# Two LSTM layers on one chip: where the layers' biases enter the gates

## Chip, cores and metric

One Trainium2 chip, all 8 cores, one launch. Every core runs the same program on the same data with the columns in its own order. The time is that of the slowest core, in microseconds of the device, as the median of several runs.

## What is computed

Images of 3 x 224 x 224 (2 of them) are cut into patches of 4 x 4, embedded into 128 features, and put behind a class token and ahead of 512 text rows: a sequence of 3649 rows for each of 2 batches. Then

```
h = concat([embed(x), txt])
h = h + lstm2(lstm1(layernorm(h)))     # H0 = 256, H1 = 128, masked steps carry h and c on
h = h + mixture_of_experts(layernorm(h))

step of one LSTM layer:
    z = x_t @ W + b + h @ U            # gates i, f, g, o
    c_new = sigmoid(f) * c + sigmoid(i) * tanh(g)
    h_new = sigmoid(o) * tanh(c_new)
    h, c = where(mask, new, old)       # mask: any feature of x_t != 0
```

The layernorm ahead of the LSTM has no gain and no offset, so the 128 features of a row add up to zero. The biases b0 and b1 are not zero.

## The kernel before

**Chunks and passes.** The sequence is cut into 32 chunks of L = 115 steps; with 2 batches that makes NC = 64 columns, which are all computed at once, step by step. A chunk's starting state is not known, so there are passes. The first one (`first_pass`, L53) runs layer 1 alone ("layer 0" in the title of the change; its 256 units are two halves, X and Y) in its last S = 90 steps, with one float16 product for each weight, and meanwhile embeds, normalises and transposes the input. Pass 1 (`lstms`, L610) runs X and Y over all 115 steps, from step 9 on with a high and a low float16 part of weights and states, and the second LSTM layer (Z, 128 units) from step 75 on. Pass 2 runs X, Y and Z over all 115 steps and compares the states at the ends with those it began with; it is repeated while they differ (in the profile it ran once). Then `mixture` does the experts.

**Masks.** `masked` says whether any step of any column is masked. The engines then branch (L846, L905, L1080): the branch `plain=True` is the one that this input takes. Masks enter the gates through row 0 of RHS, which is nonzero where a column is dead, with rows 0 to 2 of `bw` as the weights: row 0 holds -SAT or SAT for the forget and input gates, rows 1 and 2 hold the high and low part of the bias, and rows 1 and 2 of RHS are ones.

**A step in `lstms`.** PE: `recur` for X and Y (24 products each), then `project` of the next step for X and Y (for each of 4 gates one product of bw with RHS, three of w0 with XN), then `project` of Z (a gate: one with bw, six with w1) and its `recur` (12). That is 120 products of 128 x 64. The products are independent of the mask. ACT, in this order: tanh of Z's cell of the step before (tcZ), gates of X and Y (fio 128 wide: two gates in one activation, L865; tg and o 64 wide, L861), tanh of X's and Y's cells (L874), gates of Z. DVE, in this order: high part of Z's h (L961), whole (L965), forget X (L937), low part Z (L970), admit X (L941), forget Y, cell X (L953), admit Y, cell Y, own states of Z (L974), high, whole and low parts of X and Y, then forget, admit and cell of Z. Each engine keeps its own order, and semaphores tie them.

**The first pass.** Its work is laid out in slots s = -5 to 89. Slot s does step s of the LSTM (from 0 on) and one stage of each of several groups of two steps: embed, moments and keep_x for group s+5, normalise for s+4, transpose and high and low part of XN for s+3, count (of live rows) for s+2; there are NG = 58 groups. `x` has room for XR = 8 groups: keep_x of group 8 (L425) waits until SP's stores of group 0 to `own` (L271) have landed. POOL makes rstd (L301, L304) and sets constants. `split_high(k)` on ACT makes the high part of weight matrix k at the slots HIGH_AT; PE needs W0's and U0's (`w_high` 2) and `bw_in` before the first projection.

**SP's order of loads** (L227 to L266): the patch weights; piece 0 of the input (patches of 49 rows of partitions, and two loads of 64 rows); b0; b1; W0 (`weight(0)`, 128 rows of 4 KB); U0; piece 1; a wait for `bias_low`; two copies of the bias parts into bw; pieces 2, 3 and 4; W1; U1; small ones; and only then the stores of x, in 8 rows each.

Of the kernel before, what the change touches and what calls it, by code (L numbers as in the profile page):

```python
# [18 lines left out]
ALU = mybir.AluOpType  # L19
# [33 lines left out]
def first_pass(nc, own, ident, XN, CNT, RHS, LAT, patT, direct, wtokT, first, first_in, bias, bias_in, L, lstm_weights, bw,  # L53
# [25 lines left out]
    with ExitStack() as ctx:  # L79
# [39 lines left out]
        full.append(sb("full_u1", [P, u1.shape[2], u1.shape[3]])[:, :, :])  # L119
        biasf = sb("biasf", [1, NCOL])  # L120
        bparts = sb("bparts", [1, 2, NCOL], F16)
        zrow = sb("zrow", [P, P])
# [51 lines left out]
        masked_done = sem("masked_done")  # L174
        rhs_ones = sem("rhs_ones")

        zeroed = sem("a_zeroed")
# [42 lines left out]
        slots = range(-EMBED, S)  # L220
        HIGH_AT = (1 - EMBED, 3 - EMBED, SPLIT_AT - 2, SPLIT_AT - 1)
        assert SUM_AT + -(-SUMS // 2) < S - 1 and SPLIT_AT + len(LOWS) <= S and NG - COUNT <= S

        @block.sync
        def _(sp):
# [23 lines left out]
            piece(0)  # L249
            sp.dma_start(biasf[0:1, 0:4 * H0], b0.rearrange("(a n) -> a n", a=1)).then_inc(bias_loaded, 16)  # L250
            sp.dma_start(biasf[0:1, 4 * H0:], b1.rearrange("(a n) -> a n", a=1)).then_inc(bias_loaded, 16)
            weight(0)
            weight(1)
            piece(1)
            sp.wait_ge(bias_low, 1)
            sp.wait_ge(bw_done, 5)
            sp.dma_start(bw[1:2, :], bparts[:, 0, :]).then_inc(bw_in, 16)
            sp.dma_start(bw[2:3, :], bparts[:, 1, :]).then_inc(bw_in, 16)
            for k in range(2, len(CUTS)):
# [20 lines left out]
        def _(pool):  # L280
            pool.memset(ident[:, :], 0.0).then_inc(ident_done, 1)
            pool.wait_ge(ident_done, 1)
            pool.affine_select(out=ident[:, :], in_=ident[:, :], compare_op=ALU.not_equal, fill=1.0, base=0,
                               pattern=[[-1, P]], channel_multiplier=1).then_inc(ident_done, 1)
            a, b = CUTS[1]
            pool.memset(pat[:, a * NC:b * NC], 0.0).then_inc(pat_zero, 1)
            pool.memset(bw[:, :], 0.0).then_inc(bw_done, 1)
            pool.wait_ge(bw_done, 1)
            for base, n in ((0, H0), (4 * H0, H1)):
                pool.memset(bw[0:1, base:base + n], -SAT).then_inc(bw_done, 1)  # L290
                pool.memset(bw[0:1, base + n:base + 2 * n], SAT).then_inc(bw_done, 1)
            a, b = CUTS[2]
            pool.memset(pat[:, a * NC:b * NC], 0.0).then_inc(pat_zero, 1)
            pool.wait_ge(consts_done, 5)

            for i in range(NG):
                n = width(i)
                pool.wait_ge(mv_done, i + 1)
                if i >= 2:
# [4 lines left out]
                nc.gpsimd.tensor_tensor(rstd[0:n, i % 2:i % 2 + 1], var[0:n, i % 2:i % 2 + 1], nhalf[0:n, :], ALU.pow)\  # L304
                    .then_inc(rstd_done, 1)
                if i < 2:
                    a, b = CUTS[3 + i]
                    pool.memset(pat[:, a * NC:b * NC], 0.0).then_inc(pat_zero, 1)
                if i == 2:
                    pool.memset(zrow[:, :], 0.0).then_inc(pad_zero, 1)  # L310
                    pool.memset(LAT[:, L * OWN:], 0.0).then_inc(pad_zero, 1)
                    pool.memset(pick[:, :], 0.0).then_inc(pool_done, 1)
                    pool.wait_ge(pool_done, 1)
                    pool.memset(pick[0:1, :], 1.0).then_inc(pool_done, 1)

        @block.tensor
        def _(pe):
            pe.wait_ge(weights_in, 16)
            pe.wait_ge(ident_done, 2)
            pe.wait_ge(consts_done, 5)  # L320

# [34 lines left out]
            def count(i):  # L356
                n = width(i)
                pe.wait_ge(live_done, i + 1)
# [15 lines left out]
            for s in slots:  # L374
# [18 lines left out]
                if -1 <= s < S - 1:  # L393
                    if s == -1:
                        pe.wait_ge(bw_in, 32)
                        pe.wait_ge(w_high, 2)
                    pe.wait_ge(high_done, group(s + 1) + 1)
                    pe.wait_ge(dead_done, group(s + 1) + 1)
# [7 lines left out]
        def _(act):  # L406
            act.wait_ge(consts_done, 5)
            nc.scalar.activation(table[:, :], eps[:, :], ACT.Sigmoid)
            act.wait_ge(bias_loaded, 32)
            nc.scalar.activation(bparts[:, 0, :], biasf[:, :], ACT.Copy, scale=WSCALE).then_inc(bias_high, 1)  # L410

            def split_high(k):
                act.wait_ge(lstm_in[k], 16)
                nc.scalar.activation(pairs[k][1][:, 0, :, :], full[k], ACT.Copy, scale=WSCALE).then_inc(w_high, 1)
# [50 lines left out]
        def _(dve):  # L465
# [5 lines left out]
            nc.vector.memset(zeros, 0.0).then_inc(consts_done, 1)  # L471
            nc.vector.memset(ones[:, :], 1.0).then_inc(consts_done, 1)
            nc.vector.memset(RHS[:, :], 1.0).then_inc(rhs_ones, 1)
# [5 lines left out]
            nc.vector.scalar_tensor_tensor(out=bparts[:, 1, :], in0=biasf[:, :], scalar=WSCALE, in1=bparts[:, 0, :],  # L479
                                           op0=ALU.mult, op1=ALU.subtract).then_inc(bias_low, 1)  # L480

            def split_low(i):
# [73 lines left out]
            for s in slots:  # L556
# [15 lines left out]
                if exists(s + STATS):  # L572
                    aggregate(s + STATS)
                if 0 <= s - SPLIT_AT < len(LOWS):
                    split_low(s - SPLIT_AT)
# [10 lines left out]

    assert begun_done.num - weights_in.num + 1 == 72
    return range(weights_in.num, begun_done.num + 1)
# [21 lines left out]
def lstms(nc, used, XN, state, hist, hist1, w0, u0, w1, u1, bw, bias, RHS, CNT, masked, first, L, own_states, experts, b2s, small):  # L610
# [24 lines left out]
    with ExitStack() as ctx:  # L635
# [119 lines left out]
        def _(pe):  # L755
# [3 lines left out]

            def project(c, j):  # L760

                base, size, unit = (4 * H0, H1, 0) if c == Z else (0, H0, c * P)
                at = slice(j * NC, (j + 1) * NC)
                for g in range(4):
                    col = GATES[g] * size + unit
                    out = z(c, j)[:, g, :]
                    product(out, bw[:, base + col:base + col + P], RHS[:, at], start=g == 0)
                    for wp, mp in TERMS:
                        for k in range(2 if c == Z else 1):
                            weights, moving = (w1, hist[:, k, mp, (j + 1) % RING, :]) if c == Z else (w0, XN[:, mp, at])  # L770
                            product(out, weights[:, wp, k, col:col + P], moving)

# [12 lines left out]
            def one_pass(plain, a, exact, az, next_a, last=False):  # L785
# [4 lines left out]
                for j, t in iterations(a, az):  # L790
# [26 lines left out]
                    if j is not None and j + 1 < L:  # L817
                        project(X, j + 1)
                        project(Y, j + 1)
                    if t is not None:  # L820
                        project(Z, t)
                        wait(high_ready[Z], t - az)
# [5 lines left out]
                for c in (X, Y):  # L828
                    project(c, next_a)
                if last:  # L830
# [7 lines left out]
            def all_passes(plain):  # L838
                for c in (X, Y):
                    project(c, WARM[1][0])  # L840
                for number, (a, exact, az) in enumerate(WARM[1:], 1):
# [10 lines left out]
        def _(act):  # L852
# [907 lines left out]
```

## Time and profile before

| | us |
|---|---|
| median of 3 runs (lowest, highest) | 1472.84 (1472.68, 1473.86) |
| the profiled execution | 1471.92 |
| its span on the slowest core, 1 | 1469.8 |
| spans of the 8 cores | 1466.2 to 1469.8 |
| PE busy on core 1 (matmuls) | 1297.8, 88% |
| weight loads on PE | 1239.5, 84% |
| DVE / ACT / POOL busy | 1209.2 / 994.2 / 103.8 |

The stages on core 1: the first pass to about 270 us, pass 1 to 650, pass 2 from there to 1067, then the mixture to the end. PE is TensorE, PEld its weight loads, DVE is VectorE, ACT ScalarE, POOL GpSimd, SP SyncE, which here only issues DMAs. In a row of a timeline the first number is the start in us, the second the duration; "x8" is the number of instructions merged, and what stands in square brackets is the idle time of that engine ahead of the row and what ended it. In rows of windows, each engine has its busy time and its number of instructions, then come PE's granted clock (1.00 is full speed), the mean busy share of the 16 DMA engines, and GB/s. A row of groups ends with the busy time in all, the mean in ns of one, and idle time ahead.

### The profile page before, as it was taken

What the parts mean: (1) busy time and instruction counts of PE and PEld (TensorE: products, weight loads), DVE (VectorE), ACT (ScalarE), POOL (GpSimd) and SP (SyncE); (2) the same over time, 40 slices, a digit from 0 to 9 for tenths busy, and PEclk for the clock granted to TensorE, in tenths of its full rate; (3) what the DMA queues carried; (4) which work ended last, traced back from release to release, by engine and by line L of the source; (5) the groups of instructions that cost most, each with busy time, mean ns of one, the idle gap of its engine ahead of it and who ended that gap; (6) DMA issues with size and microseconds to landing.
All of it is one profiled execution on the core that took longest, in us unless ns stands there. A gap on an engine that the chain in (4) does not pass through costs nothing. (4 is left out here: it accounts for less than half of the span.)

```text
span 1469.8 us, 81565 instructions; the slowest of 8 cores (1466.2 to 1469.8 us)
## 1 busy us (share of the span) xinstructions
PE 1297.8 (88%) x33871; PEld 1239.5 (84%) x33871; DVE 1209.2 (82%) x6218; ACT 994.2 (68%) x4679; POOL 103.8 (7%) x238
## 2 busy tenths in 40 slices
PE   5588877588888899989999999999857999999998
PEld 4566656478888899989999999999746999999997
DVE  6599865489877788878888888888859999999998
ACT  4588865366645555545555555555449999999997
POOL 4133200000000000000000000000011111111100
PEclk9799875599999999989999999999969999999999
DMA  8200000222300000000000000000004000000000
GB/s 157 58 6 6 5 2 2 60 89 90 94 22 4 4 5 4 5 4 4 5 5 5 5 5 5 5 5 5 4 19 132 6 6 3 6 7 6 5 3 5
DMA packets 36731, 32.00 MB, mean 22 GB/s; under 512 B 3129, under 2 KB 31239, under 8 KB 36301
## 3 DMA queue, kind: packets, MB, share of 16 engines
q1 hardware_dynamic: 36350, 26.66, 7.2%
q8 instruction: 271, 4.44, 1.2%
q14 instruction: 110, 0.90, 0.2%
HBM read 25.70 MB, written 0.95 MB: 18 GB/s over the span
## 5 line engine op out<-in xcount | busy, mean ns | idle before, releaser
L758 PE MATMUL zX<-hist,u 128*128 128x64 f16 x5376 | 261.0, 194 | 39.3 <-DVE hist L961 34.2
L1423 ACT ACTIVATE hid<-pH,b1c 128x115 f32<-128x115 f32 x1024 | 274.3, 366 | 13.3 <-PE pH L1351 9.9
L758 PE MATMUL zY<-hist,u 128*128 128x64 f16 x5376 | 261.9, 193 | 0.0
L758 PEld LDWEIGHTS zX<-hist,u 128*128 128x128 f16 x5376 | 201.4, 98 | 50.1 <-DVE hist L961 44.6
L758 PEld LDWEIGHTS zY<-hist,u 128*128 128x128 f16 x5376 | 204.2, 98 | 0.0
L1600 DVE TENSOR_TENSOR hidp<-hid,hidp 128x460 f16<-128x460 f32 x256 | 161.6, 631 | 8.7 <-ACT hidp L1428 8.4
L758 PE MATMUL zZ<-hist,w 128*128 128x64 f16 x3720 | 147.6, 193 | 0.0
L758 PE MATMUL zX<-XN,w 128*128 128x64 f16 x2772 | 140.8, 194 | 3.6 <-issue 3.6
L758 PE MATMUL zY<-XN,w 128*128 128x64 f16 x2772 | 140.8, 194 | 0.0
L970 DVE TENSOR_TENSOR hist<-state,hist 128x64 f16<-128x64 f32 x599 | 132.6, 221 | 8.0 <-issue 0.3
L758 PE MATMUL zX<-RHS,bw 128*128 128x64 f16 x924 | 127.0, 194 | 10.1 <-issue 10.1
L758 PEld LDWEIGHTS zZ<-hist,w 128*128 128x128 f16 x3720 | 132.8, 98 | 0.1
L1363 PE MATMUL pO<-room,hidp 128*115 128x128 f16 x1728 | 122.5, 220 | 10.5 <-DVE moe L1610 10.5
L758 PE MATMUL zY<-RHS,bw 128*128 128x64 f16 x924 | 127.1, 194 | 0.0
L865 ACT ACTIVATE fioX<-zX 128x128 f32<-128x128 f32 x230 | 61.3, 267 | 96.3 <-PE zX L758 96.3
L758 PE MATMUL zZ<-RHS,bw 128*128 128x64 f16 x620 | 119.7, 193 | 2.9 <-DVE hist L970 2.9
L758 PEld LDWEIGHTS zX<-XN,w 128*128 128x128 f16 x2772 | 118.6, 99 | 3.8 <-issue 3.8
L1363 PEld LDWEIGHTS pO<-room,hidp 128*115 128x115 f16 x1728 | 107.0, 132 | 16.5 <-DVE moe L1610 12.5
L758 PEld LDWEIGHTS zY<-XN,w 128*128 128x128 f16 x2772 | 118.9, 99 | 0.0
L1351 PE MATMUL pH<-zTp,room 128*128 128x115 f16 x1728 | 113.0, 216 | 0.0
L874 ACT ACTIVATE tcZ<-state 128x64 f32<-128x64 f32 x155 | 40.0, 258 | 96.8 <-DVE state L953 96.8
L874 ACT ACTIVATE tcX<-state 128x64 f32<-128x64 f32 x230 | 59.3, 258 | 64.5 <-DVE state L953 58.7
(229 smaller groups left out, 3694.8 us busy)
## 6 DMA issues: line engine op xcount, KB each, us to landing
stage<-in_L_ffn_W SPq DMA_DIRECT2D x32, 512.0 KB, 4.7
own<-x SPq DMA_DIRECT2D x115, 4.0 KB
room<-in_rows SPq DMA_DIRECT2D x2, 800.0 KB
room<-in_rows SPq DMA_DIRECT2D x4, 384.0 KB
stage<-in_L_attn_W SPq DMA_DIRECT2D x2, 512.0 KB, 7.8
stage<-in_L_attn_U SPq DMA_DIRECT2D x1, 1024.0 KB, 9.5
room<-in_patches SPq DMA_DIRECT2D x1, 612.5 KB
room<-in_rows SPq DMA_DIRECT2D x4, 128.0 KB
```

Of the source, the lines that this page charges most:

```text
L758: return pe.matmul(out, weights, moving, start=start, stop=stop, skip_group_check=True)
L865: nc.scalar.activation(fio[c][:, 0:2, :], z(c, j)[:, 0:2, :], ACT.Sigmoid, scale=1 / WSCALE)\
L874: nc.scalar.activation(tc[c][:, :], cells[c], ACT.Tanh).then_inc(tanh_ready[c], 1)
L970: nc.vector.tensor_tensor(slot(c, 1, j), whole_h[c], slot(c, 0, j), ALU.subtract)\
L1351: mm = pe.matmul(pH[n % DEPTH][:, c * TT:(c + 1) * TT], expert(n)[0][:, wp, c * P:(c + 1) * P], zTp[:, u, zp, 0:TT], start=(wp + zp == 0), ...
L1363: mm = pe.matmul(pO[n % 2][0:TT, 0:P], hidp[:, n % DEPTH, hp, c, :], expert(n)[1][:, wp, c, :], start=(c + wp + hp == 0), stop=(c == HC - ...
L1423: ins = nc.scalar.activation(hid[:, n % DEPTH, c, :], pH[n % DEPTH][:, c * TT:(c + 1) * TT], ACT.Relu, bias=b1c[:, n, c:c + 1])
L1600: nc.vector.tensor_tensor(hidp[:, n % DEPTH, 1, :, :], hid[:, n % DEPTH, :, :], hidp[:, n % DEPTH, 0, :, :], ALU.subtract).then_inc(hid_lo ...
```

## The change

Layer 0 (X and Y). Since the features of a normalised row add up to zero, feature 0 can be left out if row 0 of W0 is taken from every other row: x @ W0 = sum over k > 0 of x_k (W0_k - W0_0). Row 0 of XN becomes one in its high part and zero in its low part, and row 0 of the weights becomes b0. SP loads rows 1 to 127 of W0, b0 into row 0, and W0's row 0 into rows 1 to 127 of the new tile `zeroth`, whose row 0 is zero; DVE subtracts (`differences`); POOL writes row 0 of XN, group by group (`one_row`). Layer 1 (Z). In the branch where nothing is masked, the bias is the bias operand of the gates' activations; for that, the two gates that had one activation get one each. In that branch the products of bw with RHS are left out for X, Y and Z. The first pass still has its product with bw, for the masks.

```diff
-        biasf = sb("biasf", [1, NCOL])
-        bparts = sb("bparts", [1, 2, NCOL], F16)
+        biasf = sb("biasf", [1, 4 * H1])
+        bparts = sb("bparts", [1, 2, 4 * H1], F16)
+        zeroth = sb("zeroth", [P, 4 * H0])
...
-        HIGH_AT = (1 - EMBED, 3 - EMBED, SPLIT_AT - 2, SPLIT_AT - 1)
+        HIGH_AT = (2 - EMBED, 3 - EMBED, SPLIT_AT - 2, SPLIT_AT - 1)
...
             piece(0)
-            sp.dma_start(biasf[0:1, 0:4 * H0], b0.rearrange("(a n) -> a n", a=1)).then_inc(bias_loaded, 16)
-            sp.dma_start(biasf[0:1, 4 * H0:], b1.rearrange("(a n) -> a n", a=1)).then_inc(bias_loaded, 16)
-            weight(0)
+            sp.dma_start(biasf[:, :], b1.rearrange("(a n) -> a n", a=1)).then_inc(bias_loaded, 16)
+            sp.dma_start(full[0][1:P, 0, :], W0[1:P, :]).then_inc(lstm_in[0], 16)
+            sp.dma_start(full[0][0:1, 0, :], b0.rearrange("(a n) -> a n", a=1)).then_inc(lstm_in[0], 16)
+            sp.wait_ge(zeroth_zero, 1)
+            sp.dma_start(zeroth[1:P, :], W0[0:1, :].to_broadcast([P - 1, 4 * H0])).then_inc(lstm_in[0], 16)
             weight(1)
             piece(1)
             sp.wait_ge(bias_low, 1)
             sp.wait_ge(bw_done, 5)
-            sp.dma_start(bw[1:2, :], bparts[:, 0, :]).then_inc(bw_in, 16)
-            sp.dma_start(bw[2:3, :], bparts[:, 1, :]).then_inc(bw_in, 16)
+            sp.dma_start(bw[1:2, 4 * H0:], bparts[:, 0, :]).then_inc(bw_in, 16)
+            sp.dma_start(bw[2:3, 4 * H0:], bparts[:, 1, :]).then_inc(bw_in, 16)
...
+            pool.memset(zeroth[0:1, :], 0.0).then_inc(zeroth_zero, 1)
...
+            pool.memset(ones[:, :], 1.0).then_inc(ones_done, 1)
...
+            def one_row(i):
+                pool.wait_ge(low_done, i + 1)
+                pool.memset(XN[0:1, 0, cols(i)], 1.0)
+                pool.memset(XN[0:1, 1, cols(i)], 0.0).then_inc(row_done, 1)
...
+                if i >= 2:
+                    one_row(i - 2)
...
-                    pe.wait_ge(high_done, group(s + 1) + 1)
+                    pe.wait_ge(row_done, group(s + 1) + 1)
...
             def split_high(k):
-                act.wait_ge(lstm_in[k], 16)
+                if k == 0:
+                    act.wait_ge(less_zeroth, 1)
+                else:
+                    act.wait_ge(lstm_in[k], 16)
...
+            def differences():
+                dve.wait_ge(lstm_in[0], 48)
+                nc.vector.tensor_tensor(full[0][:, 0, :], full[0][:, 0, :], zeroth[:, :], ALU.subtract)\
+                    .then_inc(less_zeroth, 1)
...
                 if exists(s + STATS):
                     aggregate(s + STATS)
+                if s == -EMBED:
+                    differences()
...
-                    product(out, bw[:, base + col:base + col + P], RHS[:, at], start=g == 0)
+                    begin = g == 0
+                    if not plain:
+                        product(out, bw[:, base + col:base + col + P], RHS[:, at], start=begin)
+                        begin = False
                     for wp, mp in TERMS:
...
-                            product(out, weights[:, wp, k, col:col + P], moving)
+                            product(out, weights[:, wp, k, col:col + P], moving, start=begin)
+                            begin = False
...
                 def gate(c, j, g, to, func):
+                    if plain and c == Z:
+                        return nc.scalar.activation(to, z(c, j)[:, g, :], func, scale=1 / WSCALE,
+                                                    bias=bias[:, 4 * c + g:4 * c + g + 1])
...
-                    nc.scalar.activation(fio[c][:, 0:2, :], z(c, j)[:, 0:2, :], ACT.Sigmoid, scale=1 / WSCALE)\
-                        .then_inc(fi_ready[c], 1)
+                    if plain and c == Z:
+                        gate(c, j, 0, fio[c][:, 0, :], ACT.Sigmoid)
+                        gate(c, j, 1, fio[c][:, 1, :], ACT.Sigmoid).then_inc(fi_ready[c], 1)
+                    else:
+                        nc.scalar.activation(fio[c][:, 0:2, :], z(c, j)[:, 0:2, :], ACT.Sigmoid, scale=1 / WSCALE)\
+                            .then_inc(fi_ready[c], 1)
```

The memset of `ones` moves from DVE to POOL, so `consts_done` is waited for up to 4 and not 5, and PE waits for `ones_done` before the first count; `bias_loaded` is waited for up to 16.

## Rows read from the trace of the kernel before

**Rows 1.** Cores: span and mean granted clock of PE.

```profile
core 1: 1469.8 us, clock 0.948
```

**Rows 2.** Window of pass 2; engines PE, PEld, DVE, ACT, POOL, then clock, DMA.

```profile
694.00:1062.00 368.00, 364.51 (x12420) 363.41 (x12416) 310.49 (x1978) 215.86 (x1245) 0.00 (x0) 1.00 0.02 5
```

**Rows 3.** Timeline of weight loads, pass 2: X's recurrence begins, twice.

```profile
852.96 0.30 PEld L758 LDWEIGHTS zX<-hist,u 128*128 128x128 f16 x8
...
856.46 0.30 PEld L758 LDWEIGHTS zX<-hist,u 128*128 128x128 f16 x8
```

**Rows 4.** Timeline of DVE, one step of pass 2.

```profile
854.67 0.23 DVE L961 TENSOR_TENSOR hist<-fioZ,tcZ 128x64 f16<-128x64 f32 x1 [0.39 <-ACT tcZ L874]
...
856.49 0.23 DVE L961 TENSOR_TENSOR hist<-fioY,tcY 128x64 f16<-128x64 f32 x1
...
857.17 0.22 DVE L937 TENSOR_TENSOR fcZ<-fioZ,state 128x64 f32<-128x64 f32 x1
...
857.55 0.23 DVE L953 TENSOR_TENSOR state<-fcZ,igZ 128x64 f32<-128x64 f32 x1
858.17 0.23 DVE L961 TENSOR_TENSOR hist<-fioZ,tcZ 128x64 f16<-128x64 f32 x1 [0.39 <-ACT tcZ L874]
```

**Rows 5.** Timeline of ACT in the same step.

```profile
856.13 0.26 ACT L874 ACTIVATE tcY<-state 128x64 f32<-128x64 f32 x1
856.69 0.28 ACT L865 ACTIVATE fioZ<-zZ 128x128 f32<-128x128 f32 x1 [0.30 <-PE zZ L758]
856.86 0.22 ACT L861 ACTIVATE tgZ<-zZ 128x64 f32<-128x64 f32 x1
856.97 0.23 ACT L861 ACTIVATE fioZ<-zZ 128x64 f32<-128x64 f32 x1
```

**Rows 6.** Timeline of DVE over the last steps of pass 1.

```profile
638.93 0.23 DVE L961 TENSOR_TENSOR hist<-fioX,tcX 128x64 f16<-128x64 f32 x1
...
642.43 0.23 DVE L961 TENSOR_TENSOR hist<-fioX,tcX 128x64 f16<-128x64 f32 x1
```

**Rows 7.** Timeline of weight loads, pass 1 without Z.

```profile
502.97 0.29 PEld L758 LDWEIGHTS zX<-hist,u 128*128 128x128 f16 x8 [0.57 <-DVE hist L961]
```

**Rows 8.** Timeline of SP: issues of DMAs (duration of the issue, not of the transfer).

```profile
4.24 0.36 SPq L247 DMA_DIRECT2D stage<-in_L_attn_W  x1
...
12.32 0.59 SPq L257 DMA_DIRECT2D bw<-bparts  x1
...
17.39 8.84 SPq L241 DMA_DIRECT2D room<-in_rows  x1
26.27 7.47 SPq L237 DMA_DIRECT2D room<-in_patches  x1
...
42.79 17.44 SPq L271 DMA_DIRECT2D own<-x  x25
```

**Rows 9.** Timeline of ACT: keep_x of group 8.

```profile
49.26 0.27 ACT L425 COPY x<-pE 128x128 f32<-128x128 f32 x1 [15.68 <-DMA own<-x]
```

**Rows 10.** Groups by line: busy us in all, mean ns of one, idle ahead.

```profile
L1423 ACT ACTIVATE hid<-pH,b1c 128x115 f32<-128x115 f32 x1024 | 274.3, 366 | 13.3 <-PE pH L1351 9.9 <-DVE hidp L1600 2.0
...
L865 ACT ACTIVATE fioZ<-zZ 128x128 f32<-128x128 f32 x155 | 43.1, 278 | 48.1 <-PE zZ L758 48.0
...
L1034 DVE TENSOR_TENSOR near<-shifted,begun 128x384 f32<-128x384 f32 x1 | 0.6, 553 | 0.0
```

**Rows 11.** Window of the first pass; the fifth engine is POOL.

```profile
60.00:100.00 40.00, 32.34 (x621) 27.92 (x621) 36.75 (x227) 34.72 (x195) 12.23 (x32) 1.00 0.02 7
```

**Rows 12.** Windows: DMA share and GB/s are the last two columns.

```profile
10.00:12.00 2.00, 1.34 (x5) 0.93 (x4) 1.97 (x2) 1.22 (x2) 0.00 (x0) 1.00 1.01 322
13.00:16.00 3.00, 0.00 (x0) 0.00 (x0) 2.27 (x2) 0.00 (x0) 2.92 (x3) 1.00 0.47 84
46.20:46.80 0.60, 0.00 (x0) 0.00 (x0) 0.00 (x0) 0.00 (x0) 0.00 (x0) 0.50 0.46 168
370.40:371.90 1.50, 1.50 (x56) 1.49 (x53) 1.30 (x6) 0.71 (x4) 0.00 (x0) 1.00 0.68 264
```

More of the change, by code:

```diff
@@ L175, in first_pass @@
         rhs_ones = sem("rhs_ones")
+        ones_done = sem("ones_done")
+        zeroth_zero = sem("zeroth_zero")
+        less_zeroth = sem("less_zeroth")
+        row_done = sem("row_done")
         zeroed = sem("a_zeroed")
@@ L291, in _ @@
                 pool.memset(bw[0:1, base + n:base + 2 * n], SAT).then_inc(bw_done, 1)
+            pool.memset(ones[:, :], 1.0).then_inc(ones_done, 1)
             a, b = CUTS[2]
             pool.memset(pat[:, a * NC:b * NC], 0.0).then_inc(pat_zero, 1)
-            pool.wait_ge(consts_done, 5)
+            pool.wait_ge(consts_done, 4)
+            def one_row(i):
+                pool.wait_ge(low_done, i + 1)
+                pool.memset(XN[0:1, 0, cols(i)], 1.0)
+                pool.memset(XN[0:1, 1, cols(i)], 0.0).then_inc(row_done, 1)
             for i in range(NG):
@@ L314, in _ @@
                     pool.memset(pick[0:1, :], 1.0).then_inc(pool_done, 1)
+            one_row(NG - 2)
+            one_row(NG - 1)
         @block.tensor
@@ L319, in _ @@
             pe.wait_ge(ident_done, 2)
-            pe.wait_ge(consts_done, 5)
+            pe.wait_ge(consts_done, 4)
             def product(out, weights, moving, start=False, stop=False):
@@ L357, in count @@
                 n = width(i)
+                if i == 0:
+                    pe.wait_ge(ones_done, 1)
                 pe.wait_ge(live_done, i + 1)
@@ L406, in _ @@
         def _(act):
-            act.wait_ge(consts_done, 5)
+            act.wait_ge(consts_done, 4)
             nc.scalar.activation(table[:, :], eps[:, :], ACT.Sigmoid)
-            act.wait_ge(bias_loaded, 32)
+            act.wait_ge(bias_loaded, 16)
             nc.scalar.activation(bparts[:, 0, :], biasf[:, :], ACT.Copy, scale=WSCALE).then_inc(bias_high, 1)
             def split_high(k):
-                act.wait_ge(lstm_in[k], 16)
+                if k == 0:
+                    act.wait_ge(less_zeroth, 1)
+                else:
+                    act.wait_ge(lstm_in[k], 16)
                 nc.scalar.activation(pairs[k][1][:, 0, :, :], full[k], ACT.Copy, scale=WSCALE).then_inc(w_high, 1)
@@ L471, in _ @@
             nc.vector.memset(zeros, 0.0).then_inc(consts_done, 1)
-            nc.vector.memset(ones[:, :], 1.0).then_inc(consts_done, 1)
             nc.vector.memset(RHS[:, :], 1.0).then_inc(rhs_ones, 1)
@@ L585, in _ @@
             dve.wait_ge(begun_done, 2)
-    assert begun_done.num - weights_in.num + 1 == 72
+    assert begun_done.num - weights_in.num + 1 == 76
     return range(weights_in.num, begun_done.num + 1)
@@ L758, in product, with project @@
                 return pe.matmul(out, weights, moving, start=start, stop=stop, skip_group_check=True)
-            def project(c, j):
+            def project(c, j, plain):
                 base, size, unit = (4 * H0, H1, 0) if c == Z else (0, H0, c * P)
@@ L817, in one_pass @@
                     if j is not None and j + 1 < L:
-                        project(X, j + 1)
-                        project(Y, j + 1)
+                        project(X, j + 1, plain)
+                        project(Y, j + 1, plain)
                     if t is not None:
-                        project(Z, t)
+                        project(Z, t, plain)
                         wait(high_ready[Z], t - az)
@@ L828, in one_pass @@
                 for c in (X, Y):
-                    project(c, next_a)
+                    project(c, next_a, plain)
                 if last:
@@ L839, in all_passes @@
                 for c in (X, Y):
-                    project(c, WARM[1][0])
+                    project(c, WARM[1][0], plain)
                 for number, (a, exact, az) in enumerate(WARM[1:], 1):
```

## The prediction

> **What bounds the kernel now.** I read the spans and clocks of the cores first [rows 1]: core 1 is the slowest with 1469.8 us, and the execution around it took 1471.9 us, so 2.1 us lie outside the span; the median of the three runs is 1472.84, 0.9 us above this execution. Sums below are made against 1471.9 and then moved up by 0.9.
>
> Then the windows by stage [rows 2]. In the second pass (694 to 1062 us) PE is busy for 364.5 of 368 us. PE looks like the bound, and the bias products are PE's work. To see whether the end of a time step really hangs on PE, I read one step of pass 2 engine by engine. PE begins unit X's recurrence at 852.96 and again at 856.46 [rows 3]: 120 products in 3.50 us, 29.2 ns each. Now DVE [rows 4] with ACT [rows 5]. Layer 1's h is written at 854.67 and again at 858.17, also 3.50 us later, and every piece between follows at once on another of DVE or ACT: from h of Z on, eight issues in DVE's order to Y's new cell; ACT's tanh of it at 856.13; Y's h at 856.49; three more issues and layer 1's first product at 857.17 and new cell at 857.55; and the tanh of that gives the h at 858.17 (0.62 us). No wait for a PE result lies in this ring. PE's results come early: the gates of Z are started at 856.69 and used at 857.17. So two rings of the same length run side by side. Which is the longer one is seen where PE is relieved: at the end of pass 1 the last step projects nothing for X and Y, 32 products (0.93 us) fewer, and still the h of X comes at 638.93 and 642.43, 3.50 us apart [rows 6]. The ring of DVE and ACT holds the pace. In the stretch of pass 1 without layer 1, PE sits idle for 0.57 us before each recurrence, waiting for X's h [rows 7]; the projection is done by then.
>
> The third place is the start. The DMA queue issues loads from 1 us on, one issue lasts 8.8 us and another 7.5 us, as what is ahead of them has not drained, and the first stores of x leave only at 42.79 [rows 8]. ACT waits 15.68 us, until 49.26, for the store of group 0 before it may reuse its place in the ring of x [rows 9]. PE, DVE and all else stop with it. So the end of the DMA backlog is on the path, one for one.
>
> **The change, part by part.** *Bias products.* Per step the plain branch drops 4 products for X, 4 for Y and 4 for Z: 8 x 231 + 4 x 155 = 2468, at 29.2 ns 72 us of PE time. On the path: nothing in the stretch without layer 1 (the idle 0.57 becomes 0.80 us), and nothing in the steps with it, as the ring above has no PE in it. PE's slack grows from about nothing to 0.35 us a step. What can vanish is PE's own irregularity, at most the 3.5 us that rows 2 leave idle in pass 2; I take -1, bounds 0 and -3.5.
>
> *Layer 1's gates.* One activation over two gates becomes two, and all four take a bias operand: 155 steps. Activations of 64 columns start 0.10 us apart [rows 5]. The trace has no such pair with and without a bias; the nearest are hid with one, 115 columns in 366 ns, and fioZ without, 128 columns in 278 ns [rows 10]. So a bias costs about 90 ns in duration, and I allow as much in spacing. Z's second gate then starts 0.2 us after the first and is ready by about 0.6; tanh gate by 0.8. PE finishes Z 0.35 us earlier, so the gates can start right behind tcY (at about 856.3 in rows 5), and are ready by 857.1, where DVE wants them at 857.17 and 857.30. Covered, narrowly. At the two ends of a pass nothing covers it: there fcZ follows fioZ directly; +0.25 each, **+0.5**.
>
> *Row 0 of the input.* 58 groups get two memsets of one row on POOL, behind rstd of a later group; POOL is busy for 12 of 40 us there [rows 11], a memset of one row is short, and row_done of a group is due slots later. Nothing waits: 0. The ones go to POOL, the bias parts shrink to a third (a gain at the start), differences() adds one DVE operation of 1024 columns, estimated from L1034's 384 columns in 0.55 us [rows 10] at 1.5 us, and split_high(0) moves one slot on. All of that comes ahead of ACT's stop at 33.6 us, and is covered by it.
>
> *The loads.* Here the change decides. W0, 128 rows of 4 KB in one load, becomes 127 rows; b0 goes to row 0; and W0's row 0 is sent to 127 rows of zeroth: 2 x 127 x 4096 bytes = 1.040 MB in two loads. How many of the 16 DMA engines work on a load is seen in the DMA columns [rows 12]. With 128-row loads under way (10 to 12 us) the share is 1.01, all 16. At 46.2 to 46.8 what is left is mostly the last load of patches, which has 49 rows (issued at 26.27 in rows 8): the share is 0.46, seven engines of 16. Sixteen divides 128, and seven is the largest number to 16 that divides 49. 127 is prime: nothing divides it but one. So I take it that **each 127-row load runs on one engine**, and as the 49-row loads leave nine engines idle, none helps it. One engine's speed: in the best stretch, 264 GB/s at a share of 0.68, that is 24.2 GB/s an engine; with all engines busy 322 / 16.1 = 20.0. At 24.2 the two loads take 43.0 us, against 1.4 us for this engine's sixteenth of W0 now. The Trainium skill, DMA: Bandwidth & Descriptors, section on why a DMA increments its semaphore by 16, names the case: the count is the largest number up to 16 that divides the outer dimension, 127 partitions give one engine, and it is the lowest-numbered one; by that rule, the trace agrees with its 0.46. The same page's Specifications put one engine at about 27 GiB/s (29 GB/s); an estimate by that page is 35.9 us for the two loads instead of 43.0, and a time of 1503; I stay with the row.
>
> This engine is one of the seven that the 49-row loads use, if the lowest are taken each time. Those seven drain last, and all later loads and the stores of x queue behind on it. So the stop of ACT ends later by 43.0 - 1.4, less the engine's gaps that the new work fills: the share is only 0.47 over 13 to 16 us, while SP stood in wait of bias_low, whose work on b0 is gone. I take 3 us. **+38.6**: ACT goes on at 88 instead of 49.3 us. DVE meanwhile waits in differences() until about 6 + 43 = 49 us (W0 is issued at 4.24 now [rows 8], and I give its data 2 us to begin), and the work from there to the stop takes 21 us as it does now (from 12.32 [rows 8], when DVE is done with the bias parts, to 33.58, which is 49.26 less 15.68), to 72; so the store, not W0, still ends last.
>
> Sum: 38.6 + 0.5 - 1 = +38.1; 1471.9 + 38.1 + 0.9 = 1510.9, and the answer is **1510**.
>
> **Rivals.** *The loads spread.* If a 127-row load is split unevenly over the 16 engines, it adds 0.52 MB at the 322 GB/s of rows 12, 1.6 us, into the gap at 13 to 16: 1472 to 1474. Against it: the share of 0.46. Chance 0.06.
>
> *Another engine.* If the 127 rows land on an engine outside the seven, the stores are not behind them and DVE's wait decides: 49 + 1.5 + 21 = 72 us instead of 49.3, **1495**. Chance 0.06; it is the low part of the range.
>
> *PE is the bound after all.* Then 12 products less give 0.35 us in each of 155 steps, -54 us, which outweighs the loads: 1510 - 54 = **1456**, faster. It decides where PE's ring is longer than DVE's by more than 0.25 us of 3.5. For it: PE busy 99% in rows 2. Against it: rows 6, where 32 products fewer gave nothing. The Trainium skill, Perfetto Trace Analysis, section Identifying the Most-Contended Engine, takes the busy share of weight loads as a measure of how contended PE is; here it is 363.4 of 368 us, and by that rule this rival would be the forecast. Chance 0.02.
>
> *Small ones.* The clock falls in the stretch with 0.80 us of idle: PE then issues 24 products a us, where it held 1.00 at 15.5 a us (60 to 100 us [rows 11]), so hardly. Or the test of convergence asks for one more pass, 115 x 3.5 = 403 us, since all roundings move. Together 0.01.
>
> **Numbers.** Forecast 0.85, the rest as above. The range goes from 1492 to 1527: below, the other engine and 6 us more of filled gaps; above, 20.0 instead of 24.2 GB/s (52.0 us, +9) and no gap filled (+3), with the gates a little late. A change of 0.2%, 3 us, is about what a measurement of this kernel can tell from none. Slower 0.92; within 0.2% 0.05; faster 0.03.
>
> **What would show it.** Right: over 15 to 45 us a DMA share near 1/16 with about 25 GB/s; DVE idle for over 30 us ahead of differences(); ACT's wait for the store ending near 88 us; steps of 3.50 and 3.02 us as before, with PE idle 0.3 and 0.8 us in each. Wrong: W0 complete before 20 us, or steps of 3.2 us in pass 2. If ACT's wait ends near 50 us the load step is wrong; if steps are longer than 3.51, Z's gates are.

## The result, and the profile after

The kernel after takes 1511.5 us (median of 3 runs), the kernel before, run beside it, 1472.8: a ratio of 1.026 [1.024, 1.027]. Forecast was 1510. The profiled execution took 1511.9 us; core 6 is the slowest.

An execution with one half of the chip at a lower clock is left out of every time and ratio here; for one kernel below (the stores moved, loads whole) that leaves two of four, so that no interval is given.

**The loads.** Windows of core 6, kernel after: PE, PEld, DVE, ACT and POOL with busy time and instructions, PE's clock, DMA share, GB/s.

```profile
core 6: 1510.1 us, clock 0.946
```

```profile
8.00:12.00 4.00, 2.39 (x8) 1.85 (x8) 3.36 (x8) 0.73 (x3) 0.26 (x2) 1.00 0.06 27
12.00:20.00 8.00, 0.00 (x0) 0.00 (x0) 0.00 (x0) 0.00 (x0) 3.21 (x2) 1.00 0.06 26
20.00:28.00 8.00, 0.00 (x0) 0.00 (x0) 0.00 (x0) 0.00 (x0) 0.00 (x0) 1.00 0.06 26
28.00:36.00 8.00, 0.00 (x0) 0.00 (x0) 0.00 (x0) 0.00 (x0) 0.00 (x0) 1.00 0.23 61
36.00:44.00 8.00, 0.00 (x0) 0.00 (x0) 0.00 (x0) 0.00 (x0) 0.00 (x0) 1.00 0.44 150
```

From 8 to 28 us the share is 0.06, one sixteenth, and the rate 26 to 27 GB/s: one engine works and fifteen rest, and from 12 us on so do PE, DVE and ACT. In the kernel before the share was 1.01 at 322 GB/s from 10 to 12 us [rows 12]. The timeline of SP, same core, shows that it isn't only the engine that is held:

```profile
3.79 0.24 SPq L258 DMA_DIRECT2D stage<-in_L_attn_W  x1
4.07 9.81 SPq L259 DMA_DIRECT2D stage<-in_L_attn_b  x1
13.93 0.59 SPq L261 DMA_DIRECT2D zeroth<-in_L_attn_W  x1
14.56 19.28 SPq L252 DMA_DIRECT2D stage<-in_L_attn_U  x1
33.89 2.56 SPq L242 DMA_DIRECT2D room<-in_patches  x1
...
80.37 19.91 SPq L280 DMA_DIRECT2D own<-x  x28
```

The issue of b0 lasts 9.8 us and that of U0 19.3 us; with the same bytes in loads of 112 and 15 rows (experiment 1) both are issued in under 0.5 us. So it is the load of 127 rows ahead of each that holds SP. Piece 1 follows at 33.89; in the kernel before, core 1, it was issued 28.8 us earlier:

```profile
5.12 0.47 SPq L237 DMA_DIRECT2D room<-in_patches  x1
```

The stores of x begin at 80.37 and not at 42.79 [rows 8]. DVE and ACT:

```profile
50.79 1.23 DVE L510 TENSOR_TENSOR stage<-stage,zeroth 128x1024 f32<-128x1024 f32 x1 [39.28 <-DMA zeroth<-in_L_attn_W]
```

```profile
86.87 0.27 ACT L451 COPY x<-pE 128x128 f32<-128x128 f32 x1 [17.80 <-DMA own<-x]
```

DVE waits 39.3 us in `differences` and then takes 1.23 us; ACT keeps group 8 at 86.87 instead of 49.26 [rows 9], 37.6 us later.

**The steps.** DVE, ACT and weight loads in one step of pass 2, kernel after, core 6:

```profile
891.08 0.23 DVE L1005 TENSOR_TENSOR hist<-fioZ,tcZ 128x64 f16<-128x64 f32 x1 [0.39 <-ACT tcZ L918]
...
893.58 0.22 DVE L981 TENSOR_TENSOR fcZ<-fioZ,state 128x64 f32<-128x64 f32 x1
893.71 0.22 DVE L985 TENSOR_TENSOR igZ<-fioZ,tgZ 128x64 f32<-128x64 f32 x1
...
894.59 0.23 DVE L1005 TENSOR_TENSOR hist<-fioZ,tcZ 128x64 f16<-128x64 f32 x1 [0.39 <-ACT tcZ L918]
```

```profile
892.54 0.26 ACT L918 ACTIVATE tcY<-state 128x64 f32<-128x64 f32 x1
892.71 0.52 ACT L899 ACTIVATE fioZ<-zZ,bias 128x64 f32<-128x64 f32 x2
893.12 0.32 ACT L899 ACTIVATE tgZ<-zZ,bias 128x64 f32<-128x64 f32 x1
```

```profile
892.79 0.29 PEld L791 LDWEIGHTS zX<-hist,u 128*128 128x128 f16 x8 [0.23 <-DVE hist L1005]
...
896.30 0.29 PEld L791 LDWEIGHTS zX<-hist,u 128*128 128x128 f16 x8 [0.24 <-DVE hist L1005]
```

h of Z comes 3.51 us after the last, as before (3.50, [rows 4]). PE, with 12 products less, now waits 0.23 us for h of X (0.35 were forecast). Z's gates with a bias start 0.20 us apart, without one 0.10 [rows 5]; tg is ready at 893.44, and DVE takes it at 893.71: 0.27 us to spare. The two groups of gates on ACT (busy in all, mean ns of one); before, fioZ had 278 ns for two gates in one [rows 10]:

```profile
L899 ACT ACTIVATE fioZ<-zZ,bias 128x64 f32<-128x64 f32 x465 | 130.6, 315 | 3.7 <-PE zZ L791 3.7
...
L899 ACT ACTIVATE tgZ<-zZ,bias 128x64 f32<-128x64 f32 x155 | 48.9, 315 | 0.0
```

**The account by stages.** How long each stage takes on a core, as the median of the 8 cores, in us, from the starts of instructions in the two traces (the stages left out differ by 0.2 us at most):

| | before | after | difference |
|---|---|---|---|
| group 8 kept | 49.3 | 87.0 | +37.8 |
| from there to `masked` | 217.4 | 217.4 | -0.1 |
| to the first gates of pass 1 | 10.0 | 9.4 | -0.6 |
| steps 0 to 73 of pass 1 | 222.9 | 224.1 | +1.2 |
| 152 of the steps with Z | 534.2 | 533.8 | -0.4 |
| a pass's last gates of X to the shift of its states (L1026, now L1070), pass 1 and 2 | 7.65, 7.66 | 8.03, 7.97 | +0.4, +0.3 |
| end, last instruction's | 1465.8 | 1504.5 | +38.6 |

The load step is all of it but one microsecond. The slowest cores differ by 40.3 us (1469.8 and 1510.1), more than the medians do, and core 6 shows why. Its gates of X, pass 1, and PE's weight loads:

```profile
446.66 0.28 ACT L909 ACTIVATE fioX<-zX 128x128 f32<-128x128 f32 x1 [1.31 <-PE zX L791]
452.42 0.28 ACT L909 ACTIVATE fioX<-zX 128x128 f32<-128x128 f32 x1 [4.04 <-PE zX L791]
456.25 0.28 ACT L909 ACTIVATE fioX<-zX 128x128 f32<-128x128 f32 x1 [2.12 <-PE zX L791]
```

```profile
448.36 0.29 PEld L791 LDWEIGHTS zX<-hist,u 128*128 128x128 f16 x8 [0.80 <-DVE hist L1005]
451.99 0.27 PEld L791 LDWEIGHTS zX<-hist,u 128*128 128x128 f16 x7 [2.67 <-issue]
```

```profile
446.00:452.00 6.00, 2.75 (x85) 2.52 (x84) 2.36 (x13) 1.49 (x8) 0.00 (x0) 1.00 0.36 49
452.00:458.00 6.00, 4.94 (x116) 4.66 (x115) 3.37 (x19) 2.87 (x16) 0.00 (x0) 0.72 0.01 3
```

One step lasts 5.76 us instead of 3.02, with PE idle for 2.67 us for no reason that the profile names, and in the next window the clock is at 0.72: half speed (1.2 of 2.4 GHz) in part of it, which makes the next step 0.8 us longer. Cores 4, 5 and 6 have this, 2.2 to 3.7 us each; at the same step the other cores lose 0 to 0.6 us, and no core of before loses more than 1.1 us in the whole stretch without Z. The stretch around it, with 0.80 us idle in each step, keeps its clock at 1.00. The stumble comes and goes: experiments 8 and 11 are one kernel, and it stands on two cores of the second and on none of the first. Nor does it need the change, as the kernel before with its stores moved (experiment 10) has it on one core, a step later:

```profile
398.62 0.14 PEld L764 LDWEIGHTS zY<-hist,u 128*128 128x128 f16 x3 [2.14 <-issue]
```

Its cause stays open. Another fall of the clock does go with the change. In the first steps of pass 1, which have one product for each weight, PE has 40 products a step instead of 48. Windows of core 6, before (290 to 304 us) and after (326 to 340):

```profile
290.00:297.00 7.00, 5.15 (x144) 4.44 (x144) 5.39 (x26) 5.10 (x26) 0.00 (x0) 1.00 0.01 4
297.00:304.00 7.00, 5.35 (x158) 4.87 (x159) 5.91 (x27) 5.15 (x24) 0.00 (x0) 1.00 0.43 135
```

```profile
326.00:333.00 7.00, 4.54 (x120) 3.83 (x120) 5.25 (x25) 5.21 (x26) 0.00 (x0) 1.00 0.01 4
333.00:340.00 7.00, 5.96 (x99) 5.34 (x100) 5.97 (x29) 5.13 (x21) 0.00 (x0) 0.55 0.36 105
```

The clock falls there to half speed for 3 to 7 us on 5 of 8 cores of the kernel after and on none of before; in steps 1 to 8 it does so on at least 6 of 8 cores of every kernel below that leaves out 8 or 12 products a step, and on at most 1 of those with 120. It is cheap: these steps take 20.3 to 21.1 us on the cores of after, 20.1 to 20.3 on those of before.

### The profile page after: what moved, and what is told of

Same layout as the page of the kernel before. It is cut to its first block and busy times, and to the rows that moved or that the text cites. A ratio compares the mean times of both kernels' runs of the same rounds, so it can differ in the third digit from the quotient of the medians.

```text
span 1510.1 us, 76904 instructions; the slowest of 8 cores (1504.5 to 1510.1 us)
## 1 busy us (share of the span) xinstructions
PE 1262.3 (84%) x31403; PEld 1184.2 (78%) x31403; DVE 1206.4 (80%) x6218; ACT 1041.9 (69%) x4834; POOL 121.8 (8%) x356
## 5 line engine op out<-in xcount | busy, mean ns | idle before, releaser
L791 PE MATMUL zY<-hist,u 128*128 128x64 f16 x5376 | 269.4, 194 | 0.0
L791 PE MATMUL zZ<-hist,w 128*128 128x64 f16 x3720 | 133.9, 193 | 2.9 <-DVE hist L1014 2.9
L899 ACT ACTIVATE fioZ<-zZ,bias 128x64 f32<-128x64 f32 x465 | 130.6, 315 | 3.7 <-PE zZ L791 3.7
L791 PE MATMUL zX<-XN,w 128*128 128x64 f16 x2772 | 121.2, 195 | 8.7 <-issue 8.7
L791 PE MATMUL zY<-XN,w 128*128 128x64 f16 x2772 | 121.2, 195 | 4.2 <-issue 4.2
L791 PEld LDWEIGHTS zZ<-hist,w 128*128 128x128 f16 x3720 | 119.2, 98 | 3.1 <-issue 3.1
L791 PEld LDWEIGHTS zX<-XN,w 128*128 128x128 f16 x2772 | 99.1, 99 | 8.9 <-issue 8.9
L791 PEld LDWEIGHTS zY<-XN,w 128*128 128x128 f16 x2772 | 99.0, 99 | 4.3 <-issue 4.3
L1395 PEld LDWEIGHTS pH<-zTp,room 128*128 128x128 f16 x1728 | 97.4, 99 | 1.9 <-issue 1.8
L1407 PE MATMUL pO<-w2e,hidp 128*115 128x128 f16 x1344 | 95.0, 220 | 2.7 <-DVE moe L1654 2.5
```

The source lines that it names most:

```text
L791: return pe.matmul(out, weights, moving, start=start, stop=stop, skip_group_check=True)
L1395: mm = pe.matmul(pH[n % DEPTH][:, c * TT:(c + 1) * TT], expert(n)[0][:, wp, c * P:(c + 1) * P], zTp[:, u, zp, 0:TT], start=(wp + zp == 0), ...
L1407: mm = pe.matmul(pO[n % 2][0:TT, 0:P], hidp[:, n % DEPTH, hp, c, :], expert(n)[1][:, wp, c, :], start=(c + wp + hp == 0), stop=(c == HC - ...
```

## The experiments

Times are medians; ratios are to the kernel before on the same chip (there 1477.5, 1475.7 and 1476.2 us in the three groups of four: experiments 1 to 4, 5 to 8, 9 to 12), with 95% intervals. Times of different groups are compared by their ratios only. "Kept" is the start of keep_x of group 8, median of the 8 cores: 49.3 before, 87.0 after.

**1. Both loads cut.** The same bytes, other numbers of rows.

```diff
-            sp.dma_start(full[0][1:P, 0, :], W0[1:P, :]).then_inc(lstm_in[0], 16)
+            sp.dma_start(full[0][1:113, 0, :], W0[1:113, :]).then_inc(lstm_in[0], 16)
+            sp.dma_start(full[0][113:P, 0, :], W0[113:P, :]).then_inc(lstm_in[0], 16)
...
-            sp.dma_start(zeroth[1:P, :], W0[0:1, :].to_broadcast([P - 1, 4 * H0])).then_inc(lstm_in[0], 16)
+            sp.dma_start(zeroth[1:113, :], W0[0:1, :].to_broadcast([112, 4 * H0])).then_inc(lstm_in[0], 16)
+            sp.dma_start(zeroth[113:P, :], W0[0:1, :].to_broadcast([15, 4 * H0])).then_inc(lstm_in[0], 16)
```

> The kernel after, with each of the two 127-row loads (W0's rows 1 to 127 and the copies of row 0) cut in one of 112 and one of 15 rows; the same bytes. Theory A (the number of rows decides how many DMA engines work on a load; 112 gives 16, 15 gives 15): both loads take about 3 us, ACT's wait for the stores of group 0 ends at 49 to 51 us instead of 87, and the time is 1471 to 1476. Rival B (the copies all read the same 4 KB row, and that is slow by itself): the wait ends near 67 us, 1490. Rival C (not the transfer, but the extra issues and the semaphore on SP are late): nothing changes, 1511. Rival D (PE was the bound, and the loads hid a gain of 54 us): 1418.

Measured: 1474.3 us, 0.998 [0.997, 0.999]; kept at 52.2, 1 us later than expected. Windows of its core 2:

```profile
4.00:8.00 4.00, 1.06 (x4) 0.93 (x4) 4.00 (x1) 0.63 (x1) 2.46 (x7) 1.00 0.88 183
8.00:12.00 4.00, 2.52 (x9) 1.86 (x8) 3.36 (x8) 0.53 (x2) 0.26 (x2) 1.00 0.99 166
```

All engines work from the start. The loss is undone by the number of rows alone; B, C and D are out. With the loads mended the change is not a loss but a small gain, 0.2%, which the interval just tells from none.

**2. Only the copies cut.** W0's 127 rows stay in one load.

> The kernel after, with only the copies of W0's row 0 cut in 112 and 15 rows; rows 1 to 127 of W0 stay one load. Theory A: one load of 520 KB on one engine at 26 GB/s is 20 us, half of the two, so half of the delay stays: ACT's wait ends at 67 to 70 us, and the time is 1490 to 1494. Rival B (the broadcast is what is slow): 1472 to 1476. Rival E (the two loads run on two engines at the same time, and the second of them costs nothing): 1511 as with both.

Measured: 1493.7 us, 1.011 [1.009, 1.013]; kept at 69.2, half-way between 52.2 and 87.0. The two loads run one behind the other on one engine, and each delays group 8 by 17 to 18 us.

**3. The load alone, in the kernel before.**

```diff
-            weight(0)
+            sp.dma_start(full[0][1:P, 0, :], W0[1:P, :]).then_inc(lstm_in[0], 16)
+            sp.dma_start(full[0][0:1, 0, :], W0[0:1, :]).then_inc(lstm_in[0], 16)
```

> The kernel before, with W0 loaded as one row and 127 rows in place of 128 at once, and nothing else changed. Theory A: the same one-engine load, without any of the rest of the change: ACT's wait ends at 66 to 69 us instead of 49, and the time is 1489 to 1493. Rival C or B: 1473, no change.

Measured: 1494.2 us, 1.012 [1.010, 1.015], just above the range; kept at 66.1. The load does it without the change. The rest is in the steps (table below): on its slowest core they took 541.4 us in place of 534.

**4. The products alone left out of the kernel before.** Biases and masks are then missing from passes 1 and 2.

> The kernel before, without the products of bw with RHS in passes 1 and 2 (biases and masks of both layers are left out there; the first pass keeps them); loads, gates and all else as before. Theory A (the ring of DVE and ACT holds the pace at 3.50 us, PE only keeps up with it): 1470 to 1473, steps with layer 1 still 3.50 us, steps without it 3.02. Rival D (PE is the bound in the steps with layer 1): each of 155 steps is 0.35 us shorter, 1418. Should the states at the chunks' ends need one more pass, the time is some 400 us longer, and the steps still tell the two apart.

Measured: 1888.7 us, with one more pass, the case that was named. The steps with Z in pass 2 have a median of 3.500 to 3.506 us on the 8 cores, as before (3.500 to 3.507), those without 3.02. Twelve products in 120 less give nothing in the median step: D is out. What they change is the number of long steps (table below).

**5. All products kept beside the new gates.** Layer 1's bias then comes in twice. Experiment 1's kernel, and in it:

```diff
-                    if not plain:
+                    if True:
```

> The kernel after with both loads cut in 112 and 15 rows, and with all 12 products of bw with RHS a step kept in passes 1 and 2 (for layer 0 they add nothing, for layer 1 its bias comes in twice); layer 1's gates stay two activations with the bias as operand. PE again has 120 products a step, 3.50 us. Theory A (the gates of Z fit only because PE, with 12 products less, is done with Z earlier): tanh's gate of Z is ready about 0.1 us too late for DVE, steps of 3.60 us, 155 times 0.1 = +15 us on the kernel with the cut loads, 1486 to 1492. Rival F (the gates are covered in any case): steps of 3.50, 1472 to 1476. Should the doubled bias ask for one more pass, the steps tell it.

Measured: 1484.0 us, 1.005 [1.003, 1.007]; the mean step of pass 2, without its first, is 3.576 to 3.581 us on the 8 cores, against 3.515 to 3.520 in experiment 1. ACT and DVE in one of its steps, core 0:

```profile
863.89 0.52 ACT L901 ACTIVATE fioZ<-zZ,bias 128x64 f32<-128x64 f32 x2 [0.27 <-PE zZ L793]
864.30 0.32 ACT L901 ACTIVATE tgZ<-zZ,bias 128x64 f32<-128x64 f32 x1
```

```profile
864.45 0.22 DVE L983 TENSOR_TENSOR fcZ<-fioZ,state 128x64 f32<-128x64 f32 x1
864.65 0.23 DVE L987 TENSOR_TENSOR igZ<-fioZ,tgZ 128x64 f32<-128x64 f32 x1
```

The gates wait for PE; tg is ready at 864.62, and DVE takes it at 864.65, 0.20 us after fcZ instead of 0.13. Theory A holds in kind: the new gates need the time that the dropped products free. Its size was too high: 0.06 us a step, 9.7 us over 152 steps (543.2 against 533.5 us in experiment 1), not 15; F is out.

**6. Layer 1 undone.** Experiment 1's kernel with Z's products and its single activation as before.

> The kernel after with both loads cut in 112 and 15 rows, and with layer 1 as in the kernel before: its 4 products of bw kept, one activation for two gates, no bias operand; layer 0's 8 products a step are left out as in the change. Theory A: the ring of DVE and ACT sets the steps in both, 3.50 us, so within 0.1% of the kernel with the cut loads; at the two ends of a pass the gates cost 0.25 us less each, 0.5 us in all. Rival G (the two activations with a bias cost something in each step): 0.05 to 0.2 us a step, 8 to 30 us faster than with them.

Measured: 1472.7 us, 0.998 [0.997, 0.999], the same ratio as experiment 1; the 152 steps take 533.2 us here and 533.5 there. From a pass's last gates of X to the shift of its states it takes 7.65 us in each pass where experiment 1 has 7.97: the gates cost 0.32 us at a pass's end. G is out.

**7. The stores moved, the loads whole.** SP's new order:

```diff
-            for k in range(2, len(CUTS)):
-                piece(k)
+            piece(2)
+            stores(0, XR)
+            piece(3)
+            stores(XR, 2 * XR)
+            piece(4)
+            stores(2 * XR, 3 * XR)
             weight(2)
...
-            for i in range(NG):
+            stores(3 * XR, NG)
```

`stores(a, b)` is the old loop over groups a to b - 1, waits for `copied` included.

> The kernel after with its two 127-row loads whole, but with the stores of x moved ahead in SP's order: piece 2, stores of groups 0 to 7, piece 3, stores of 8 to 15, piece 4, stores of 16 to 23, W1, U1 and the small loads, the rest of the stores. Theory A (two limits stand one behind the other: the drained queue at 87 us, and DVE's wait for W0 until 48 us with 21 us of work behind it): the first is gone, the second stays; group 8 is kept at 69 to 73 us, and the time is 1491 to 1497. Rival H (one engine's backlog holds the stores as before, since the loads of pieces 1 and 2 are still ahead of them): 80 us or later, 1504 or more.

Measured: the profiled execution took 1497.2 us, another 1494.0; kept at 68.6. H is out: the queue is no longer the limit, and DVE's wait in `differences` is, 18 us earlier. DVE has W0 at 50.46 us (core 0), as in the kernel after, and the work from there to group 8 takes the rest. It is the second limit of the prediction (72 us, 1495).

**8. The stores moved and both loads cut.**

> The same order of stores, with both loads cut in 112 and 15 rows. Theory A (ACT's stop of 21 us for the stores of group 0 is one for one on the path in the kernel with the cut loads): ACT has no wait of over 2 us for own, PE's clock does not fall at 38 us, masked is known at 247 to 253 us instead of 269.7, and the time is 1452 to 1458. Rival I (the next thing in line is late: the data of piece 3, or the stores of group 8 behind it): a new wait of 5 to 15 us near 50 to 65 us, and 1460 to 1470.

Measured: 1456.5 us, 0.987 [0.985, 0.989]; kept at 32.5, `masked` known at 252.2 us. The waits of ACT from 28 to 100 us, before that in experiment 1 and below in this kernel:

```profile
ACT x L453 <- DMA own<-x: 21.0, 1, 21.0
```

```profile
ACT room L487 <- DVE state L566: 5.4, 27, 0.2
ACT XN L463 <- PE pX L383: 2.7, 1, 2.7
```

The stop of 21 us is gone, one wait of 2.7 us, ending at 45.1, is new (a small part of rival I), and the kernel beats both kernels of the pair. Theory A was wrong on the clock: it still falls, later and for less time, on 7 of 8 cores. A window of core 3:

```profile
46.00:50.00 4.00, 4.00 (x71) 3.91 (x69) 3.39 (x23) 3.15 (x18) 1.30 (x6) 0.73 0.29 46
```

So the gain is not quite one for one: group 8 is kept 19.7 us earlier than in experiment 1, `masked` is known 17.5 us earlier (252.2 and 269.7).

**9. 125 rows.** Each 127-row load cut in 125 and 2.

> The kernel after with each of the two 127-row loads cut in 125 rows and 2 rows. Theory A (the engines at work are the largest number to 16 that divides the rows; 5 for 125): engine shares of 25 rows and one more of 4 KB, twice, 8.2 us at 26 GB/s on five engines, where the cut in 112 and 15 gives 2.5 us; so about 5 us more than that kernel, ACT's wait ends at 55 to 59 us, and 1477 to 1482. While these loads run the DMA share is near 5/16, 0.31, plus what other loads use. Rival J (only a prime number of rows, or 127, is bad): as with 112 and 15, 1472 to 1475. Rival K (all odd numbers of rows run on one engine): as the change, 1511.

Measured: 1479.8 us, 1.002 [1.001, 1.004]; kept at 57.0, 4.8 us after experiment 1's. A window of its core 6, the lowest share while these loads run:

```profile
15.00:16.00 1.00, 0.00 (x0) 0.00 (x0) 0.00 (x0) 0.00 (x0) 0.20 (x1) 1.00 0.34 132
```

0.34 of 16 is 5.4 engines, at 132 GB/s, five times 26. J and K are out: neither is a prime special nor an odd number bad; what counts is what divides.

**10 to 12. What the change is worth with the start mended.**

> The kernel before with the stores of x moved ahead in SP's order, as in the faster version of the kernel after. Theory A (with ACT's stop gone, the change without its two bad loads is worth nothing, since PE is not the bound): the stop of 15.7 us goes here too, 1453 to 1458, within 0.3% of the faster version. Rival L (the products saved count once the stop is gone): 1462 or more.

> The faster version again (kernel after, loads cut in 112 and 15 rows, stores moved ahead), to stand on the same chip as the two others: 0.985 to 0.990 of the kernel before.

> The faster version with each load of patches, 49 rows, cut in 48 and 1 (16 engines and one in place of seven). Theory A: the patch loads end earlier by half and more, but after the stores have moved little waits for them; the first embeddings start up to 1 us earlier: 0 to 2 us less than the faster version. Rival M (the seven engines are what pieces 2 and 3 wait for): 3 to 6 us less.

Measured: 1462.3 us, 0.991 [0.989, 0.993], for the kernel before with the stores moved; 1456.8, 0.987 [0.985, 0.988], for experiment 8's again; 1458.8, 0.988 [0.986, 0.989], with patches in 48 and 1 rows. The last gained nothing, where theory A allowed 0 to 2 us and M 3 to 6. The first is above A's range (at most 1458, and within 0.3%; the difference is 0.4%) and in rival L's (1462 or more): the products saved do count once the stop is gone. It is in the steps, and not in the median one. Sum of 152 of the steps with Z (all but the first of pass 2 and those at the joints), from the starts of X's gates, and how many of them took over 3.53 us, on the 8 cores:

| kernel | products a step | sum, us | steps over 3.53 us |
|---|---|---|---|
| before | 120 | 533.6 to 535.0 | 12 to 22 |
| before, W0 as 127 and 1 rows | 120 | 535.8 to 541.4 | 25 to 54 |
| before, stores moved | 120 | 533.7 to 538.0 | 15 to 40 |
| before, without the products (experiment 4) | 108 | 533.0 to 533.8 | 10 |
| after | 108 | 533.6 to 534.1 | 12 |
| experiment 8 | 108 | 533.2 to 533.8 | 12 |
| experiment 6 | 112 | 533.0 to 533.5 | 10 |

So it looks in the trace of before, core 6, X's gates:

```profile
597.21 0.26 ACT L865 ACTIVATE fioX<-zX 128x128 f32<-128x128 f32 x1
600.81 0.26 ACT L865 ACTIVATE fioX<-zX 128x128 f32<-128x128 f32 x1
604.34 0.26 ACT L865 ACTIVATE fioX<-zX 128x128 f32<-128x128 f32 x1
608.13 0.26 ACT L865 ACTIVATE fioX<-zX 128x128 f32<-128x128 f32 x1
612.21 0.26 ACT L865 ACTIVATE fioX<-zX 128x128 f32<-128x128 f32 x1
```

Steps of 3.60, 3.53, 3.79 and 4.08 us. The last one begins at 608.13, and in it PE stops where nothing holds it that the profile shows:

```profile
609.90 0.10 PEld L758 LDWEIGHTS zZ<-RHS,bw 128*128 128x128 f16 x1 [0.52 <-issue]
```

With 120 products PE has no slack, a stumble of it makes a longer step, and the cores differ; with 108 or 112 it has some, and all cores show 10 or 12 long steps. Experiment 4, where nothing else is changed, shows that it is the products. As the slowest core counts, that is worth up to 4.2 us between the two kernels with the stores moved (538.0 and 533.8), of 5.5 us measured (3.7 between the two profiled executions). Group 8 is also kept 0.8 to 1.2 us later in the kernel before with the stores moved (33.3 against 32.5 and 32.1). The rest was not settled.

## Why the prediction was right, and where its terms were off

- **What bounds the kernel: right, but one of its two supports does not hold.** The ring of DVE and ACT holds 3.50 us with 108, 112 or 120 products (3.58 in experiment 5, where the gates come late), and experiment 4 shows it with nothing else changed. The reading of rows 6 does not. The h of X at 642.43 hangs on the recurrence that PE begins at 639.25, and the 32 products are left out only behind it, at 640.66 (core 1 of before):

```profile
639.25 0.30 PEld L758 LDWEIGHTS zX<-hist,u 128*128 128x128 f16 x8
...
640.66 0.10 PEld L758 LDWEIGHTS zZ<-RHS,bw 128*128 128x128 f16 x1
```

So the h of X at 642.43 had its products before PE was relieved, and the 3.50 us tell nothing of a relieved PE. What carried the forecast was the chain read in rows 4 and 5. The rule of the Trainium skill, Perfetto Trace Analysis, section Identifying the Most-Contended Engine, would have made PE the engine to relieve, with its weight loads busy for 363.4 of 368 us; here the measurement decides against it.
- **The loads: right in mechanism and sum, by terms that cancel in part.** One engine carries each load (share 0.06), and both run one after the other (experiments 1, 2, 3, 9). Its rate was taken as 24.2 GB/s and is 26, so the two loads are 40.0 us and not 43.0; the gaps that they fill were taken as 3 us, and with a measured delay of 37.8, 40.0 - 1.4 - 37.8 leaves 0.8. The two errors are of opposite sign, which is luck. The divisor rule of the Trainium skill, DMA: Bandwidth & Descriptors, section on why a DMA increments its semaphore by 16, stands at three more points: 125 rows on five engines, 127 on one, 112 on all. Its 27 GiB/s, 29 GB/s, is above the 26 seen here.
- **What is late behind it: right.** ACT's wait ended at 86.87 us (88 forecast), DVE had W0 at 50.79 (49), and with the stores moved the second limit was 68.6 (72). The way there was in part another. The prediction had the stores late because they share the one engine with the loads; but SP itself is held for 29 us in two issues (9.8 and 19.3), and piece 1 leaves 28.8 us late whichever engine it needs. Whether another engine would have spared the stores, as the rival had it, no run shows. And the sign of a DMA share near 1/16 over 15 to 45 us held only to 28 us: then the share is 0.23 and 0.44.
- **Products: nothing in the steady step, right; the term for PE's irregularity (-1, bounds 0 and -3.5) was right for this pair** (-0.4 median, -0.9 on the worst core), but its bound was too narrow for others: -4.2 us between experiments 10 and 8 or 11.
- **Z's gates: right.** Covered in the steps, 0.27 us to spare; 0.32 us at a pass's end (0.25 forecast). That the cover is PE's freed time is shown by experiment 5.
- **The clock: given too little, and looked for in the wrong stretch.** The stretch with 0.80 us of idle keeps 1.00. Not looked at were the steps ahead of it, where the clock falls on 5 of 8 cores, for at most 0.9 us. The fall after the stumble of PE makes the next step 0.8 us longer on the slowest core, which loses 3.7 us in all there; the stumble itself comes and goes between executions of one kernel. Both lie inside the range.

## What to carry to other kernels

Before a load is cut by a row, look at what divides the number of rows: 127 for 128 took a load from sixteen engines to one and cost 17 to 18 us each, though it carried fewer bytes; 112 and 15 rows instead bring it back. The price falls on whoever stands behind in the queue, so read which buffer is freed by a store that was issued last, and issue it as soon as its data is there: that alone gave 0.9% here, more than the change itself. Of two rings of the same length, relieving the one that does not hold the pace moves no steady step, but makes its stumbles harmless, which shows in the slowest of eight cores. And before a row is taken as showing a relieved engine, see that the work left out lies ahead of what the row times.

## What was not expected of the hardware

- A single engine moved rows of 4 KB at 26 to 27 GB/s; with all sixteen busy it was 20 GB/s each (322 over 16.1, [rows 12]).
- An activation over 64 columns takes 315 ns with a bias operand; two of them follow each other at 0.20 us, without one at 0.10.
- With 120 products a step and the old gates, 12 to 54 of 152 steps are longer than 3.53 us, other numbers on each core and in each kernel; with 0.23 us of slack it is 12 of 152 on all 8 cores of each of the 8 kernels of the changed form with 108 products, and 10 in experiment 4.
- One step of the stretch without Z, the 45th or 46th, is 1.3 to 3.0 us longer on 11 of the 112 cores in the 14 traces, in kernels of both forms: PE stops in it, and the profile names nothing that it waits for.
